# First attention in four slots of a head pair with scores on row halves; linear attention's state as (head, value, key)

## What was changed

In the first attention the eight slots of a head become four slots of a pair. The q of a pair is one tile without zeros, and the scores of its two heads are matmuls of 64 rows each, on partitions 0 to 63 and 64 to 127, into the two S banks. Masked scores are kept four deep. The projections are made in the order q, v, k, q, v, k, in slots 0, 1, 1, 2, 2, 3. Transposes come one slot after their scores and alternate between two PSUM banks; the attention output has one bank. GpSimd scales a pair with two instructions instead of four. In linear attention the state and its product with q are held as (head, value, key).

```diff
+USES = ("q01", "v0", "k01", "q23", "v1", "k23")
+SLOT = (0, 1, 1, 2, 2, 3)
-        sneg = sb("sneg", [P, 2, 3, P])
+        sneg = sb("sneg", [P, 4, 3, P])
-        G, Sb, Ob, PTb, Mb = bank[0:2], bank[2:4], bank[4:6], bank[6], bank[7]
+        G, Sb, Ob, Mb, PTb = bank[0:2], bank[2:4], bank[4], bank[5], bank[6:8]
...
 scale_probs (GpSimd)
-                for h in (2 * j, 2 * j + 1):
-                    pool.tensor_scalar(pr[:, h % 4, 0, :], pr[:, h % 4, 0, :], rden[:, u, 0, h:h + 1], None, ALU.mult)
-                    pool.tensor_scalar(pr[:, h % 4, 1:3, :], pr[:, h % 4, 1:3, :], rden[:, u, 1, h:h + 1], None, ALU.mult)\
-                        .then_inc(S["scaled"], 1)
+                pool.tensor_tensor(pr[:, h2, 0, :], pr[:, h2, 0, :], bc(rows[:, 0, :, None], [P, 2, P]), ALU.mult)
+                late = pr[:, h2, 1:3, :].rearrange("p h n s -> p h (n s)")
+                pool.tensor_tensor(late, late, bc(rows[:, 1, :, None], [P, 2, 2 * P]), ALU.mult).then_inc(S["scaled"], 1)
...
 scores (TensorE)
-                for tb in range(TB):
-                    mm = pe.matmul(Sb[h % 2][:, tb * P:(2 * tb + 1) * P], qz[:, u, h, tb * P:(tb + 1) * P],
-                                   kp[:, u, h // 2, 0:(tb + 1) * P], start=True, stop=True)
+                wait(pe, S["max_done"], H0 * b + 2 * j)
+                for tb in reversed(range(TB)):
+                    for half in range(2):
+                        rows = slice(DH0 * half, DH0 * half + DH0)
+                        mm = pe.matmul(Sb[half][:, tb * P:(2 * tb + 1) * P], qp[rows, u, j, tb * P:(tb + 1) * P],
+                                       kp[rows, u, j, 0:(tb + 1) * P], start=True, stop=True)
...
 attention (TensorE), one slot
+                        scores(b, u, j)
+                    ... values(b, u, j - 2), or of the sequence before
+                    ... front(b + 1, 1 - u, n) for the projections of this slot
+                    ... project_out(b - 1, j - 2) in slots 2 and 3
+                    ... transpose_probs(b, j - 1), or the last pair of the sequence before
...
 attention (VectorE), one slot
+                        row_max(b, u, 2 * j)
+                        row_max(b, u, 2 * j + 1)
+                    ... add_pos(b + 1, 1 - u, mine[0])
+                        reciprocals(b, u, j)
...
 add_pos (VectorE)
-                    for half in range(2):
-                        rows = slice(64 * half, 64 * half + 64)
-                        h0 = 2 * pair0 + half
-                        ins = dve.scalar_tensor_tensor(out=qz[rows, u, h0:h0 + 3:2, :], in0=ps[rows], scalar=SCALE0,
-                                                       in1=bc(pos_sb[rows, 1:2, :], [64, 2, T]), op0=ALU.mult, op1=ALU.add)
+                    dve.scalar_tensor_tensor(out=qp[:, u, pair0:pair0 + 2, :], in0=ps, scalar=SCALE0,
+                                             in1=bc(pos_sb[:, 1:2, :], [P, 2, T]), op0=ALU.mult, op1=ALU.add)\
...
 l_outer (GpSimd)
-                pool.tensor_tensor(kv[:, k4, :].rearrange("p (h i j) -> p h i j", h=H1, i=DH1),
-                                  bc(kk[:, :, :, None], shape), bc(vk[:, :, None, :], shape), ALU.mult).then_inc(l["kv"], 1)
+                pool.tensor_tensor(kv[:, k4, :].rearrange("p (h j i) -> p h j i", h=H1, i=DH1),
+                                  bc(kk[:, :, None, :], shape), bc(vk[:, :, :, None], shape), ALU.mult).then_inc(l["kv"], 1)
...
 l_query (VectorE)
-                state = bank[2 + 2 * u + c][:, :].rearrange("p (h i j) -> p h i j", h=H1 // 2, i=DH1)
-                o = qs[:, c * 512:(c + 1) * 512].rearrange("p (h j i) -> p h i j", h=H1 // 2, i=DH1)
-                dve.tensor_tensor(o, state, bc(q[:, hs, :, None], shape), ALU.mult)
+                state = bank[2 + 2 * u + c][:, :].rearrange("p (h j i) -> p h j i", h=H1 // 2, i=DH1)
+                o = qs[:, c * 512:(c + 1) * 512].rearrange("p (h j i) -> p h j i", h=H1 // 2, i=DH1)
+                dve.tensor_tensor(o, state, bc(q[:, hs, None, :], shape), ALU.mult)
```

More of the change, by code:

```diff
@@ L229, in build_model @@
             nt_ps="the first two sequences' rows turned, in PSUM (TensorE)",
-            nt_sb="a tile of turned rows in SBUF (ScalarE)",
+            nt_sb="a sequence's turned rows in SBUF (ScalarE)",
             g_full="a projection in a G bank (TensorE)",
@@ L233, in build_model @@
             g_act="v taken from a G bank (ScalarE)",
-            s_full="a head's scores in PSUM (TensorE)",
-            max_done="its masked scores in SBUF, with the rows' maxima (VectorE)",
+            s_full="a pair of heads' scores in PSUM (TensorE)",
+            max_done="a head's masked scores in SBUF, with the rows' maxima (VectorE)",
             p_exp="its exponentials and their sums (ScalarE)",
-            pt_ps="the exponentials turned, in PSUM (TensorE)",
+            r_done="1 / sums of a pair of heads (VectorE)",
+            scaled="a pair's exponentials times 1 / sums (GpSimd)",
+            pt_ps="a head's probabilities turned, in PSUM (TensorE)",
             pt_sb="and in SBUF (ScalarE)",
-            r_done="1 / sums of a pair of heads (VectorE)",
-            scaled="a head's exponentials divided by their sums (GpSimd)",
-            o_full="a pair of heads' output, channels on partitions, in an O bank (TensorE)",
+            o_full="a pair of heads' output, channels on partitions, in the O bank (TensorE)",
             at_sb="two pairs' output in SBUF (ScalarE)",
@@ L453, in g_wait @@
                     return
-                if prev < 4:
-                    wait(pe, S["g_dve"], 4 * pb + prev + 1)
-                else:
[L457 to L468, removed]
-                g_wait(b, use)
[L470 to L473, removed]
+                if USES[prev] in QK:
+                    wait(pe, S["g_dve"], 4 * pb + QK.index(USES[prev]) + 1)
+                else:
+                    wait(pe, S["g_act"], 2 * pb + int(USES[prev][1]) + 1)
@@ new lines, in front @@
+            def front(b, u, use):
+                wait(pe, S["nt_sb"], b + 1)
+                g_wait(b, use)
+                if USES[use] in QK:
+                    n = QK.index(USES[use])
+                    for j in range(2):
+                        col = (n % 2 * NPAIR + n // 2 * 2 + j) * P
+                        mm = pe.matmul(G[use % 2][:, j * T:(j + 1) * T], wqkv_sb[:, col:col + P], nT[:, u, :],
+                                       start=True, stop=True)
+                else:
+                    tb = int(USES[use][1])
+                    mm = pe.matmul(G[use % 2][:, :], nT[:, u, tb * P:(tb + 1) * P], wqkv_sb[:, 2 * H0 * DH0:3 * H0 * DH0],
@@ L493, in transpose_probs, with turn_norm @@
[L493 to L500, removed]
+            def turn_norm(b, u):
+                wait(pe, S["n_ready"], b + 1)
+                wait(pe, S["pt_sb"], H0 * (b - 2) + 4)
+                for tb in range(TB):
+                    pe.transpose(PTb[tb][:, 3 * P:4 * P], n_tok[:, u, tb, :], ident_f)
@@ new lines, in scores @@
+            def scores(b, u, j):
+                if j in (0, 2):
+                    wait(pe, S["g_dve"], 4 * b + 2 + j)
+                wait(pe, S["max_done"], H0 * b + 2 * j)
[4 more added lines that the diff above has]
+                                       kp[rows, u, j, 0:(tb + 1) * P], start=True, stop=True)
+                mm.then_inc(S["s_full"], 1)
@@ L502, in turn_route, with transpose_probs @@
+            def transpose_probs(b, j):
+                wait(pe, S["scaled"], NPAIR * b + j + 1)
+                for h in (2 * j, 2 * j + 1):
+                    wait(pe, S["pt_sb"], H0 * b + h - 1)
+                    for n in range(3):
+                        mm = pe.transpose(PTb[h % 2][:, n * P:(n + 1) * P], pr[:, h % 4, n, :], ident_f)
+                    mm.then_inc(S["pt_ps"], 1)
+            def turn_route(b, u):
                 wait(pe, rs("rn_ready", 0), b + 1)
                 if within(b + 3, 0, B + 1):
-                    wait(pe, S["pt_sb"], H0 * (b + 3) + tb - 2)
+                    wait(pe, S["pt_sb"], H0 * (b + 3) - 2)
@@ L505, in turn_route @@
                 else:
                     wait(pe, S["pt_sb"], H0 * B)
-                    wait(pe, rs("rt_sb", 0), 2 * b + tb)
-                mm = pe.transpose(PTb[:, 3 * P:4 * P], rn[:, u, tb, :], ident_f)
+                    wait(pe, rs("rt_sb", 0), b)
+                for tb in range(TB):
+                    mm = pe.transpose(PTb[tb][:, 3 * P:4 * P], rn[:, u, tb, :], ident_f)
                 if not within(b + 3, 0, B + 1):
@@ L564, in attention @@
             def attention(b, u, turn):
-                for h in range(H0):
+                for j in range(NPAIR):
                     if within(b, 0, B):
[L567 to L576, removed]
+                        scores(b, u, j)
+                    if j >= 2:
@@ L577, in attention @@
                         if within(b, 0, B):
-                            transpose_probs(b, h - 3)
```

(115 more changed lines are left out.)

98 lines of the change are left out of this document (37 added, 61 removed).

## The program it belongs to

```python
# layer 0: causal softmax attention, H = 8 heads of D = 64, all float32
q = q + pe; k = k + pe
scores = einsum('bhtd,bhsd->bhts', q, k) / sqrt(D)
scores = where(causal, scores, -inf)
attn = einsum('bhts,bhsd->bhtd', softmax(scores), v)
out = einsum('btf,ef->bte', attn, Wo)

# layer 1: linear attention, 16 heads of D = 8; q and k are elu(.) + 1
S = S + k[..., :, None] * v[..., None, :]      # running state, one step per token
z = z + k
y = einsum('bhi,bhij->bhj', q, S) / (sum(q * z) + EPS)
```

## Where the time went without the edit

| what | value |
|---|---|
| time, median of 3 runs | 873.53 us (870.19 to 873.69) |
| the profiled execution: its time | 873.15 us |
| its span in the profile | 871.4 us |
| TensorE busy over the span | 600.8 us (69%) |
| VectorE busy | 522.6 us (60%) |
| GpSimd busy | 473.5 us (54%) |
| ScalarE busy | 409.6 us (47%) |
| 40 to 320 us: the 128x256 score matmuls recorded (two for each head) | 210 |
| granted clock 40 to 320 us, and 530 to 680 us | 1.00, 1.00 |

### Profiler output for the unedited kernel

How to read it: one execution, slowest core, us unless ns; L and a number is a source line. 1 busy time by engine, 2 the same in 40 slices (tenths; PEclk the granted TensorE clock), 3 DMA queues, 4 the chain that set the end, 5 groups by cost and what they waited for, 6 DMA issues and landing times.

```text
span 871.4 us, 16117 instructions
## 1 busy us (share of the span) xinstructions
PE 600.8 (69%) x3715; PEld 447.6 (51%) x3715; DVE 522.6 (60%) x1847; ACT 409.6 (47%) x1476; POOL 473.5 (54%) x685
## 2 busy tenths in 40 slices
PE   4889999999999998710399938888888511002883
PEld 3667777777667776500299923345444400001772
DVE  3665555555555554340288838999999577601772
ACT  1666666666666666410166624566666500000441
POOL 3676666666655556427345437566666500174673
PEclk9999999999999999955599968999999755555997
DMA  9733000000000000001122230000000000011330
GB/s 341 244 85 85 1 1 1 0 0 0 0 0 0 0 0 2 1 16 53 50 67 70 64 100 0 2 1 1 0 0 0 0 0 1 10 53 56 85 92 25
DMA packets 37103, 32.80 MB, mean 38 GB/s; under 512 B 5784, under 2 KB 34203, under 8 KB 36800
## 3 DMA queue, kind: packets, MB, share of 16 engines
q1 hardware_dynamic: 32512, 23.73, 9.4%
q0 software_dynamic: 4544, 8.54, 2.9%
HBM read 18.45 MB, written 14.71 MB: 38 GB/s over the span
## 4 chain that ended last, share of the span: by engine, by line
DVE 18%; issue 13%; PE 13%; POOL 9%; DMA 3%; ACT 1%; DVEq 1%; POOLq 0%; ACTq 0%; SPq 0%
POOL sorted L394 7%; PE bank L619 4%; DVE num L1216 4%; PE bank L627 4%; DVE arena L1203 2%; DVE geT L1298 2%; DMA out<-yo,ids 1%; POOL out L400 1%; DVE yl L1237 1%; DVE lden L1228 1%; DVE ph L1190 1%; DVE rdn L1232 1%; PE bank L612 1%; PE bank L676 1%; DVE arena L1210 1%
## 5 line engine op out<-in xcount | busy, mean ns | idle before, releaser
L994 DVE CUSTOM_DVE_ANT_0 sneg<-bank,cf 128x128 f32<-128x128 f32 (+1 forms) x256 | 81.5, 355 | 121.9 <-PE bank L489 96.8
L374 POOL TENSOR_SCALAR pr<-pr,rden 128x128 f32<-128x128 f32 x128 | 77.4, 604 | 127.9 <-DVE rden L1003 127.9
L375 POOL TENSOR_SCALAR pr<-pr,rden 128x256 f32<-128x256 f32 x128 | 118.1, 923 | 0.0
L394 POOL DMA_INDIRECT sorted<-xt,slots x64 | 61.8, 965 | 96.6 <-DVE slots L1131 77.7
L489 PE MATMUL bank<-arena 128*128 128x128 f32 (+1 forms) x512 | 104.8, 327 | 0.0
L776 ACT ACTIVATE pr<-sneg,mneg 128x128 f32<-128x128 f32 x128 | 51.4, 402 | 113.6 <-DVE mneg L994 113.4
L846 ACT ACTIVATE fnT<-bank 128x128 f32<-128x128 f32 x78 | 22.2, 284 | 173.5 <-PE bank L612 173.4
L612 PE MATMUL bank<-cf,fn 128*128 128x128 f32 x78 | 24.1, 310 | 105.7 <-DVE fn L953 105.0
L416 POOL TENSOR_TENSOR arena<-ph,lv 128x1024 f32<-128x1024 f32 x32 | 62.5, 1954 | 45.6 <-DVE ph L1190 45.6
L489 PEld LDWEIGHTS bank<-arena 128*128 128x128 f32 x512 | 74.4, 191 | 17.9 <-issue 14.8
L953 DVE TENSOR_SCALAR fn<-xr 128x128 f32<-128x128 f32 x78 | 27.4, 352 | 86.5 <-DMA xr<-sorted 85.8
(11 more groups left out here) (189 smaller groups left out, 1506.6 us busy)
## 6 DMA issues: line engine op xcount, KB each, us to landing
sorted<-pad SPq DMA_DIRECT2D x78, 66.0 KB, 1.8
xr<-sorted SPq DMA_DIRECT2D x78, 66.0 KB, 1.9
w_sb<-in_w SPq DMA_DIRECT2D x1, 4624.0 KB, 14.2
xt<-in_x SPq DMA_DIRECT2D x4, 512.0 KB, 9.0
w_sb<-in_w SPq DMA_DIRECT2D x1, 2048.0 KB, 17.8
xt<-x_mid SPq DMA_DIRECT2D x4, 512.0 KB, 6.0
sorted<-xt,slots POOLq DMA_INDIRECT x64, 2.3
wqkv_sb<-in_wqkv SPq DMA_DIRECT2D x1, 768.0 KB, 6.5
```

What stands on the lines that cost most here:

```text
L374: pool.tensor_scalar(pr[:, h % 4, 0, :], pr[:, h % 4, 0, :], rden[:, u, 0, h:h + 1], None, ALU.mult)
L375: pool.tensor_scalar(pr[:, h % 4, 1:3, :], pr[:, h % 4, 1:3, :], rden[:, u, 1, h:h + 1], None, ALU.mult)\
L394: pool.indirect_dma_start(dst, bass.IndirectOffsetOnAxis(ap=slots[:, t:t + 1].bitcast(u32), axis=0), xt[:, t, :], None).then_inc(rs("scatt ...
L994: ins = dve.tensor_tensor_reduce(sneg[:, h % 2, tb:2 * tb + 1, :].rearrange("p n s -> p (n s)"), Sb[h % 2][:, tb * P:(2 * tb + 1) * P], ma ...
```

## Expected

TensorE was taken to bound the first attention and VectorE linear attention. Savings of 64 us and 19 us took 873.5 to 790 us; the stated prediction was 792 us, range 768 to 824.

## Measured

The edit saved 7.8% of the run time.

The changed kernel takes 803.59 us (median of 4 runs, 802.08 to 804.89) against 871.93 us for the kernel before on the same chip (870.19 to 873.69): a ratio of 0.9216, 95% interval 0.9184 to 0.9247. The profiled execution has a span of 800.8 us, where the span before was 871.4.

A forecast was written before the change was run, and what follows sets the result against it.

The forecast's parts named there:

- That TensorE bounds the first attention: First attention: TensorE busy 258 of 280 us, nothing else above 180; VectorE's loop near TensorE's 3.9 us a slot.
- The term for the row halves: First attention: a pair's scores on row halves cost about 0.87 us, saving 0.65 us a pair, 2.6 a sequence.
- The length of a sequence: First attention: a sequence falls from 21.3 to 17.3 us, with 15.6 us of TensorE work; 64 us saved in all.
- Linear attention: Linear attention: VectorE's query product falls from 1,043 ns to 0.69 us, 23 us in 64, about 19 reaching the end.
- The estimate of 1.6 us for GpSimd's pair: First attention: GpSimd's scaling as wide tensor-tensor work takes 1.6 us a pair instead of 3.1.
- The four-deep copies of the scores: First attention: score copies held four deep let VectorE run ahead; no separate size given.
- The way to a slower kernel: First attention: maxima and exponentials stop overlapping, 5.6 us a slot; with linear gain lost, 893 us; slower had chance 0.03.

## Review

### Why the prediction was nearly right, and which term was off

**The main cause.** The change took the time from 871.93 to 803.59 us, 68 us. The largest part is that TensorE, which sets the pace of the first attention, no longer waits there: with the scores still over whole rows, the four-slot order together with its smaller edits saved 30.0 us (821.3 us against 851.3 us for the kernel with only the linear layout changed), and TensorE was busy 249.86 of 250 us. Its work stayed as it was: by the single records of the traces a sequence takes 21.4 us in the kernel before, 19.6 of them work, and 19.7 us with four slots over whole rows, all of it work. What went are TensorE's waits for ScalarE's copies of the probabilities. Who waited for them from 40 to 290 us (us in total, times), in the kernel before and then with four slots over whole rows:

```profile
  PEld bank L532: 24.2, 33
  PE bank L532: 18.9, 37
```

```profile
  PEld bank L537: 0.3, 1
```

The second part is the linear layout, 19.6 us by itself. The third is the row halves, 17.7 us (821.3 to 803.6).

**That TensorE bounds the first attention was right.** Bringing back GpSimd's slow scaling raised its busy time in 250 us from 107 to 182 us and cost 3.0 us, none of it in the steady part, where a sequence takes 18.48 us either way. Writing q in two passes again gave VectorE 12 us more and cost nothing.

**The term for the row halves was mis-sized.** The prediction had 0.65 us of TensorE time for a pair's scores, 2.6 us less a sequence (42 us in all). The two halves do run at once: with all 128 rows a pair took 1.41 us from the start of its scores to the start of the values, with half rows 0.85 us, and the matmuls of the two heads start 7 ns apart. But that is 0.85 and not 0.65, and the transposes ahead took 0.75 us against 0.65 with whole rows. So a pair saved 0.46 us of TensorE's work, 1.8 us a sequence or 29 us in all. The Trainium skill's page "TensorEngine Tiling (Array Packing)", section Key Properties, says that changing the tiling mode drains the engine. The trace agrees as far as it goes: each passage from transposes to half-row scores took 0.10 us more than to whole-row scores, and the first projection behind the column-split values is 1.13 us long in the view where a later one is 1.03 us.

**Part of what the row halves freed turned into waits.** Of 29 us of work taken from TensorE, 17.7 us reached the end. With whole rows TensorE hardly stood in the steady part (0.14 us in 250); with half rows three of the four slots show 1.01 to 1.12 us from the scores to the values where 0.85 us is the cost without a wait. The chain that ends there, in a timeline of the changed kernel:

```profile
185.86 0.92 PE L493 MATMUL bank<-arena 64*128 64x256 f32 x8
...
186.98 0.29 DVE L1003 CUSTOM_DVE_ANT_0 sneg<-bank,cf 128x128 f32<-128x128 f32 x1 [1.03 <-PE bank L493]
...
187.66 0.40 ACT L780 ACTIVATE pr<-sneg,mneg 128x128 f32<-128x128 f32 x1 [0.81 <-DVE mneg L1003]
...
189.43 0.57 ACT L810 ACTIVATE aT<-bank 128x512 f32<-128x512 f32 x1
...
189.91 0.58 ACT L775 ACTIVATE vv<-bank 128x512 f32<-128x512 f32 x1
...
190.38 0.85 ACT L788 ACTIVATE pT<-bank 128x384 f32<-128x384 f32 x2
...
191.29 0.63 PEld L537 LDWEIGHTS bank<-pT,vv 128*64 128x64 f32 x8 [0.28 <-ACT pT L788]
```

From the scores at 185.86 to the values at 191.29 the chain takes 5.43 us, and now carries two heads. In the eight slots the chain took 3.19 us for each head, with 2.67 us of TensorE's work beside it. This is the reading of the 30 us: the steps between the engines (1.0 to 1.1 us from scores to maxima, 0.7 to 0.8 us on to the exponentials) are paid once for a pair, 2.7 us a head, and TensorE's work of a slot covers nearly all of it. The run that moved the values behind the transposes and the projection in the eight slots supports it: their wait vanished, the transposes waited for the same copies instead, and the kernel took 15 us more. But those transposes waited for their one bank to be copied out, and the new order also brings a second one. Which edit counts most, the pairing itself or this second bank, wasn't tried apart, so the part of the pairing remains argued.

**The length of a sequence.** The prediction said 17.3 us, with 15.6 us of TensorE work, come from 21.3 us with 18.2 us of work. Added up from start to start in the changed kernel, the work is 17.8 us: four times the scores, values and transposes (0.85 + 0.80 + 0.75) is 9.6, the six projections 5.6, output projection 1.8, router and normalised rows 0.8. With the short waits a sequence takes 18.5 us (the scores of the first slot at 182.00 and again at 200.48). The count of the work before was too low as well, and the busy time could have told: 258.35 of 280 us is 19.7 us of a 21.3 us sequence, not 18.2. Most of it lies around the values: they take 0.80 us to the next start, and the scores ahead of them at least 0.83 us, where a head's scores ahead of transposes take 0.65. So the prediction counted 3.1 us a sequence as waits and issue, and counted on 1.4 of them, where some 1.7 us were waits and some 1.1 of them went. Both terms were too large: 1.8 us of work saved instead of 2.6, and 1.1 us of waits instead of 1.4. With the start and the end of the stage, the first attention gave 51 us by the starts of its last normalised row in the two traces, or 48 us by the runs, and not 64.

**Linear attention came out near the forecast.** Predicted were 0.69 us a product and 19 us; measured were 0.68 us and 18.4 us by the starts of its last division, 19.6 us with this part alone. VectorE was busy 147 of 150 us before, so what its query product gave back arrived. The prediction took 19 of 23 us without a working: the product became 0.35 us shorter, but from its start to the next instruction's only 0.31 us (0.91 to 0.60), 20 us in 64. That the stride of 8 elements in the writing made the old product slow fits the numbers, but the order of the repeated factor changed with it.

**Smaller steps.** The estimate of 1.6 us for GpSimd's pair met 1.66 us. The four-deep copies of the scores were given a part in letting VectorE run ahead; by the program they can hardly have one, since the reciprocals of a pair already wait for both its exponentials before the next maxima (argued from the order, not tried). The way to a slower kernel, maxima and exponentials that no longer overlap, did not come: VectorE waited 3.2 us for its reciprocals in 250 us, and a slot took 4.6 us on average, not 5.6.

### What to carry to other kernels

Count an engine's work from start to start of its groups, and count the passages between matmul shapes as work of their own; a saving inside a group is partly given back there. Where the pacing engine stands a little at one place in every slot, follow the chain that ends there before moving the waiting instruction: moving it sent the wait to the transposes, while the order with two heads in one pass of the chain removed it. Before counting on waits, set the counted work against the busy time: here 1.5 us a sequence that had been taken for waits were work. What a layout gives the busiest engine is counted from start to start too: VectorE was 98% busy, and of 20 us so counted 18.4 to 19.6 reached the end.

### What was not expected of the hardware

- Four half-row matmuls of two heads took the same 0.85 to 0.86 us whether they were issued alternating between the halves or head by head; in both cases the first matmuls of the two heads started within 13 ns of each other.
- GpSimd's tensor-tensor product with a broadcast factor took 616 ns for 256 elements and 1,039 ns for 512, where its tensor-scalar product took 604 ns for 128 and 923 ns for 256.
- VectorE's 128x128 normalisation, 0.34 us alone, took up to 1.08 us beside those tensor-tensor products, and at most 0.40 us beside the tensor-scalar ones, which overlapped 26 of the 64 normalisations for more than half of their time. In the changed kernel the two end together:

```profile
181.48 0.61 POOL L377 TENSOR_TENSOR pr<-pr,rden 128x256 f32<-128x256 f32 x1 [4.04 <-DVE rden L1012]
181.49 1.68 DVE L962 TENSOR_SCALAR rn<-xt 128x128 f32 x2
...
182.05 1.04 POOL L379 TENSOR_TENSOR pr<-pr,rden 128x512 f32<-128x512 f32 x1
```

The Trainium skill's page "SBUF — State Buffer", section Who interferes with whom, says that VectorE's tensor-scalar can take the port pair it shares with GpSimd and that whoever comes second is blocked for the whole instruction. The trace agrees for the tensor-tensor products: two normalisations that would take 0.7 us end at 183.17, with GpSimd's second product at 183.09. Beside GpSimd's tensor-scalar products no such wait shows. It costs nothing here: without it the steady sequence was no shorter, 18.48 us.
